# Reading an edge's rank in the sort of a two-layer GNN kernel: one maximum over the tiles from PSUM in place of a product and a sum

## The chip, the cores and the metric

The kernel runs on one core of a Trainium2 chip. The time is the device time of one execution in microseconds (us). The kernel before took 2813.38 us, the median of 3 runs (2811.25 to 2818.18).

## The reference

There are 6250 nodes with 512 features and 106250 edges (`src`, `dst`, `edge_weight`). Two message passing layers run one after the other:

```
h = relu(layernorm(x));  x = x + segment_sum(h[dst] * w, src) @ W0.T
h = relu(layernorm(x));  x = x + relu(segment_sum((h @ W1)[dst] * w, src))
```

The sum over edges goes by the source node. In both layers the kernel multiplies the nodes by the weights first (`support`), and then gathers and sums rows of the product. For the sum it wants the edges ordered by the tile of 128 nodes that their source lies in; there are 49 tiles. Only this ordering, the sort, is touched by the change.

## The kernel before, in words

**Stages.** Edges are loaded as 125 partitions x 850 columns. The first 135 us make a one-hot of every edge's tile (`onehot`, f16, 49 values for each edge), count edges by tile, and work out where each tile begins. Then comes the sort, then two gather-and-sum loops, one for each layer, which take most of the span. Layer 0's dense part (layer norm, transposes, product with W0) is spread over the first stages: two node tiles (a "slot" each) in every block of the sort.

**The sort.** It goes over 17 blocks of 50 edge columns (`sort_step`, b = 0 to 16, and a last step without new ranks), in 5 groups of 10 columns each. Blocks 0 and 1 are written out, blocks 2 to 13 are a hardware loop of 6 rounds with two blocks each, blocks 14 to 16 and the last step are written out. In a step b, TensorE makes ranks for block b (two groups ahead) and permutes block b-1.

For a group of 10 columns:

- TensorE, `rank` (L746, L750): a matmul of the f16 triangle `before` with 490 columns of the one-hot, and ten small matmuls (49 columns) that add what stands in earlier columns and blocks. In PSUM there is then, for each of 125 x 10 edges and each of 49 tiles, the number that this edge would have in that tile. Two PSUM banks are used in turn (4 and 5), so `rank` waits until VectorE has read the bank two groups back (`ranked_done`).
- VectorE, `rank` (L1018, L1022): multiplies these 490 numbers by the one-hot, which leaves the edge's own tile, into `ranked`, and sums over the 49 tiles into `place`.
- VectorE, `places` (L1027 to L1038), once per block: converts 50 places to integers, splits each into a row and a column by shifts and masks, and converts both to float.
- VectorE, `operands` (L1047, L1050, L1053): for the block before, compares the columns and rows with `iota` to make the two operands of the permutation; it waits for the permutation two groups back (`permuted`).
- ScalarE, `weigh` (L1323): ten activations per group, which put the edge weights into the operand. It waits for L1047.
- TensorE, `permute` (L762): ten f32 matmuls per group, which put each edge in its place in PSUM. It waits for L1053 and for `weigh`.
- ScalarE, `units` (L1311, L1313): copies a finished block from PSUM, one block later; GpSimd (L570) then scatters it to DRAM with 13 indirect DMAs.
- ScalarE's queue zeroes a block's one-hot by a DMA once it was read (`zero_onehot`, which waits for `ranked_done`).

In groups 0 and 2 of each block all engines also do their part of a slot: TensorE 4 transposes (L635) and 4 f32 matmuls with 512 columns (L644), VectorE statistics of one tile (L883, L885, L876, L878), ScalarE the normalization and two copies. The order of an engine's work is that of the code, and semaphores are its only ties to the others. The loops of TensorE, VectorE, ScalarE, GpSimd and SyncE are separate.

The whole sort shares only its start (tables made before) and its end (all scatters landed, then the table is read back) with its neighbours.

Of the kernel before, what the change touches and what calls it, by code (L numbers as in the profile page):

```python
# [33 lines left out]
F32 = mybir.dt.float32  # L34
F16 = mybir.dt.float16
I32 = mybir.dt.int32
ACT = mybir.ActivationFunctionType
AX = mybir.AxisListType
DVE = mybir.EngineType.DVE

P = 128
# [6 lines left out]
TILES = -(-NODES // P)  # L48
LAST = NODES - (TILES - 1) * P
EP = 125  # L50
EC = EDGES // EP
BC = 50
BLOCKS = EC // BC
GC = 10
GROUPS = BC // GC
# [4 lines left out]
UNIT_LOG = 2  # L60
# [28 lines left out]
TABLE_ROWS = 3 * ZW * P // UROW  # L89
TW = TILES + 1  # L90
MASKS = 6
assert EP * EC == EDGES and BLOCKS * BC == EC and GROUPS * GC == BC
assert EARLY + BT * BLOCKS == TILES + 1 and EARLY % 4 == 0 and 2 * COUNTING + 4 <= BLOCKS
assert COUNTING + 3 + (UCOLS + 1) // 2 == EARLY
assert EP * BC // UNIT + TILES <= 2048
assert BODY % U == 0 and SPAN == 6 * H and PARTS == 4 and 2 * BODIES + 1 == TILES and SPREAD_CHUNKS <= CHUNKS
assert OH % 2 == 0 and ZW % ZR == 0 and SPILL + BLOCKS * BLOCK_UNITS <= TABLE_ROWS
assert EP * BC + TILES * (UNIT - 1) <= BLOCK_UNITS * UNIT and TCHUNKS * CHUNK_UNITS <= TABLE_ROWS
# [2 lines left out]
def build_gnn(nc, x, src, dst, edge_weight, w0, w1, out):  # L101
    with ExitStack() as ctx:
        def sb(name, shape, dt):
            return ctx.enter_context(nc.sbuf_tensor(name, shape, dt))

        def bcast(ap, axis, n):

            shape = list(ap.shape)
            shape.insert(axis, n)
            return ap.unsqueeze(axis).to_broadcast(shape)  # L110

        def sem(name):
            return ctx.enter_context(nc.semaphore(name))
# [15 lines left out]
        def carve(partitions, shape, dt):  # L129
            size = 1  # L130
            for n in shape:
                size *= n
            at, carved[0] = carved[0], carved[0] + size
            assert carved[0] <= U * D
            ap = row_ring[0:partitions, at:at + size]
            if dt != F32:
                ap = ap.bitcast(dt)
            if len(shape) == 2:
                ap = ap.rearrange("p (a b) -> p a b", a=shape[0])
            if len(shape) == 3:  # L140
                ap = ap.rearrange("p (a b c) -> p a b c", a=shape[0], b=shape[1])
            return ap
# [37 lines left out]
        edge_loc = carve(EP, [EC], I32)  # L180
        edge_tile = edge_loc.bitcast(F32)
        edge_pack = edge_src.bitcast(F32)
        place = sb("place", [EP, BC], F32)
        place_i = sb("place_i", [EP, BC], I32)
        prow_i = sb("prow_i", [EP, BC], I32)
        pcol_i = sb("pcol_i", [EP, BC], I32)
        prow = [sb(f"prow{h}", [EP, BC], F32) for h in range(2)]
        pcol = [sb(f"pcol{h}", [EP, BC], F32) for h in range(2)]
        ranked = [carve(EP, [GC, TILES], F32) for h in range(2)]
        col_count = sb("col_count", [P, BLOCKS, TW], F16)  # L190
        units_i = sb("units_i", [TILES, BLOCKS], I32)
        units_f = sb("units_f", [TILES, BLOCKS], F32)
# [24 lines left out]
        spill = sb("spill", [P, BLOCKS], F32)  # L217
        before = sb("before", [EP, EP], F16)
        pick = sb("pick", [EP, 2 * P - 1], F16)
        col_before = sb("col_before", [P, BC], F16)  # L220
        ones16 = sb("ones16", [P, 1], F16)
        ones32 = sb("ones32", [TILES, 1], F32)
# [41 lines left out]
        w0t_ready = sem("w0t_ready")  # L264
        w0_copied = sem("w0_copied")
        rank_ready = sem("rank_ready")
        ranked_done = sem("ranked_done")
        placed = sem("placed")
        place_steps = sem("place_steps")
        perm_steps = sem("perm_steps")  # L270
# [46 lines left out]
        fin_ready = sem("fin_ready")  # L317
        fin_stored = [sem(f"fin_stored{j}") for j in range(4)]

        FILLS = 14  # L320
        CONSTANTS = 17

        def wait_alone(eng, signal, value):


            if isinstance(value, int):
                eng.wait_ge(signal, value)
            else:
                value = eng.to_reg(value)
                eng.wait_ge(filled, FILLS)  # L330
                eng.wait_ge(signal, value)
# [195 lines left out]
        @block.gpsimd  # L527
        def _(pool):
            g = nc.gpsimd
            for buf, value in ((before, 1.0), (pick, 0.0), (col_before, 1.0), (ones16, 1.0), (ones32, 1.0),  # L530
                               (col_count, 0.0), (tile_before, 1.0), (tile_after_neg, -1.0),
                               (tile_chunks, float(CHUNK_UNITS)), (tile_same, 0.0), (ident, 0.0), (zeros, 0.0),
                               (eps, EPS)):
                g.memset(buf[:], value).then_inc(filled, 1)
# [16 lines left out]
            for buf in (tile_same, ident):  # L551
                g.affine_select(out=buf[:], in_=buf[:], compare_op=ALU.not_equal, fill=1.0, base=0,
                                pattern=[[1, buf.shape[1]]], channel_multiplier=-1).then_inc(constants, 1)

            g.affine_select(out=pick[:], in_=pick[:], compare_op=ALU.not_equal, fill=1.0, base=-(P - 1),
                            pattern=[[1, 2 * P - 1]], channel_multiplier=0).then_inc(constants, 1)
            pool.wait_ge(constants, 12)


            g.memset(col_before[64:65, :], float(UNIT)).then_inc(constants, 1)  # L560
# [65 lines left out]
        def _(pe):  # L626
# [113 lines left out]
            def rank(b, h, gr):  # L740
                no = (GROUPS * h + gr) % 2
                group = b * GROUPS + gr
                if not isinstance(b, int) or group >= 2:
                    pe.wait_ge(ranked_done, group - 1)
                at = bank[4 + no]
                mm(at[0:EP, 0:GC * TILES], before[:], onehot[:, bass.ds(group * GC * TILES, GC * TILES)],  # L746
                   start=True, stop=False)
                for i in range(GC):
                    k = gr * GC + i
                    last = mm(at[0:EP, i * TILES:(i + 1) * TILES], col_before[:, k:k + 1].to_broadcast([P, EP]),  # L750
                              col_count[:, bass.ds(b, 1), 0:TILES].rearrange("p a t -> p (a t)"),
                              start=False, stop=(i == GC - 1))
                last.then_inc(rank_ready, 1)
# [99 lines left out]
        def _(dve):  # L853
# [160 lines left out]
            def rank(b, h, gr):  # L1014
                no = (GROUPS * h + gr) % 2
                group = b * GROUPS + gr
                dve.wait_ge(rank_ready, group + 1)
                v.tensor_tensor(ranked[no][:], bank[4 + no][0:EP, 0:GC * TILES].rearrange("p (k t) -> p k t", k=GC),  # L1018
                                onehot[:, bass.ds(group * GC * TILES, GC * TILES)]
                                .rearrange("p (k t) -> p k t", k=GC), ALU.mult).then_inc(ranked_done, 1)  # L1020
                dve.wait_ge(ranked_done, group + 1)
                v.tensor_reduce(place[:, gr * GC:(gr + 1) * GC], ranked[no][:], AX.X, ALU.add).then_inc(placed, 1)  # L1022

            def places(b, h):

                dve.wait_ge(placed, b * GROUPS + GROUPS)
                v.tensor_copy(place_i[:], place[:]).then_inc(place_steps, 1)  # L1027
                dve.wait_ge(place_steps, b * 5 + 1)
                v.tensor_scalar(prow_i[:], place_i[:], UNIT_LOG, P - 1, ALU.logical_shift_right, ALU.bitwise_and)\
                    .then_inc(place_steps, 1)  # L1030
                v.tensor_scalar(pcol_i[:], place_i[:], 7 + UNIT_LOG, UNIT_LOG, ALU.logical_shift_right,
                                ALU.logical_shift_left).then_inc(place_steps, 1)
                dve.wait_ge(place_steps, b * 5 + 3)
                v.scalar_tensor_tensor(out=pcol_i[:], in0=place_i[:], scalar=UNIT - 1, in1=pcol_i[:],
                                       op0=ALU.bitwise_and, op1=ALU.bitwise_or).then_inc(place_steps, 1)
                v.tensor_copy(prow[h][:], prow_i[:]).then_inc(place_steps, 1)
                dve.wait_ge(place_steps, b * 5 + 5)
                v.tensor_copy(pcol[h][:], pcol_i[:]).then_inc(prep, 1)  # L1038
                dve.wait_ge(prep, b + 7)

            def operands(b, h, gr):
                no = (GROUPS * h + gr) % 2
                group = b * GROUPS + gr
                c = bass.ds(group * GC, GC)
                if not isinstance(b, int) or group >= 2:
                    dve.wait_ge(permuted, group - 1)
                v.tensor_tensor(perm_col[no], bcast(iota[0:EP, 0:COLS], 1, GC),  # L1047
                                bcast(pcol[h][:, gr * GC:(gr + 1) * GC], 2, COLS), ALU.is_equal)\
                    .then_inc(perm_steps, 1)
                v.tensor_tensor(perm_row[no], bcast(iota[0:EP, :], 1, GC),  # L1050
                                bcast(prow[h][:, gr * GC:(gr + 1) * GC], 2, P), ALU.is_equal)
                dve.wait_ge(perm_steps, group + 1)
                v.tensor_tensor(perm_val[no][:, :, 0, :], perm_col[no], bcast(edge_pack[:, c], 2, COLS), ALU.mult)\  # L1053
                    .then_inc(perm_ready, 1)
# [136 lines left out]
        def _(act):  # L1191
# [134 lines left out]

            def zero_onehot(b):

                wait_alone(act, ranked_done, b * GROUPS + GROUPS)
                act.dma_start(acc[:, bass.ds(b * ZW, ZW)].rearrange("p (z w) -> p z w", z=ZR), zeros_wide)\  # L1330
                    .then_inc(onehot_zeroed, 16)

# [128 lines left out]
```

## Time and profile before

| | |
|---|---|
| median of 3 runs | 2813.38 us |
| the profiled execution, its own time | 2817.27 us |
| its span (first to last instruction) | 2815.4 us |
| TensorE, matmuls, busy over the span | 86% |
| VectorE busy | 80% |
| GpSimd busy | 68% |
| ScalarE busy | 20% |
| the sort on TensorE | 134.4 to some 546 us |
| the two gather loops | from 576 us to the end |

Busy shares are means over stages; what a change inside the sort is worth is read from the sort's own stretch. "Idle before" in a row is the time its engine stood still ahead of it, with what released it. `PE` is TensorE's matmul side and `PEld` its weight loads, `DVE` VectorE, `ACT` ScalarE, `POOL` GpSimd.

### The profile page before, as it was taken

Reading aid. Unit: us, or ns where it says so; the run is one execution under the profiler, and the core shown is the slowest. Engines: PE = TensorE matmul, PEld = TensorE weight load, DVE = VectorE, ACT = ScalarE, POOL = GpSimd, SP = SyncE. Lnnn points to the kernel's source line nnn. Section 1 sums busy time; section 2 is a strip of 40 time slices with the busy share of each in tenths; the row PEclk is TensorE's granted clock in tenths of the full one; section 3 lists DMA queues with packets and bytes.
Section 4 is the critical chain, followed back from the end, with each engine's and each line's share of the span. In section 5 each row is a group of like instructions: output and inputs, shape, how many; then the busy total and the mean of one; then the engine's idle time right before and its main releaser. Section 6 shows DMA issues by size and latency. Waiting matters only on the chain.

```text
span 2815.4 us, 38948 instructions
## 1 busy us (share of the span) xinstructions
PE 2414.4 (86%) x7439; PEld 1046.7 (37%) x7439; DVE 2260.0 (80%) x4586; ACT 555.9 (20%) x1926; POOL 1901.0 (68%) x1997
## 2 busy tenths in 40 slices
PE   5899999778899989889989987888888888888887
PEld 2477778523333333333333332222222222222222
DVE  7789999667878888788888876777887777778776
ACT  2366666501111111111111120000000000000000
POOL 1025555667777777777777756777777777777775
PEclk9899999889999999999999999999999999999999
DMA  4222222167777787777778766777777777777776
GB/s 127 89 73 69 70 74 65 43 194 242 243 241 241 242 246 241 240 251 243 242 242 243 244 205 197 230 230 230 232 232 231 230 230 229 229 230 229 229 231 190
DMA packets 212320, 564.47 MB, mean 200 GB/s; under 512 B 41855, under 2 KB 55764, under 8 KB 212274
## 3 DMA queue, kind: packets, MB, share of 16 engines
q0 software_dynamic: 146272, 457.16, 54.4%
q1 hardware_dynamic: 40810, 70.49, 7.8%
q10 hardware_dynamic: 25192, 36.27, 3.6%
q8 instruction: 20, 0.33, 0.1%
q14 instruction: 26, 0.21, 0.0%
HBM read 499.04 MB, written 54.07 MB: 196 GB/s over the span
## 4 chain that ended last, share of the span: by engine, by line
PE 35%; issue 24%; DVE 18%; POOL 11%; DMA 8%; DVEq 2%; ACT 1%; POOLq 0%; ACTq 0%; SPq 0%
PE bank L806 28%; POOL row_ring L584 11%; DMA row_ring<-support,staged_index 7%; PE bank L644 4%; DVE work L1097 3%; DVE acc L1105 2%; DVE work L1053 2%; DVE acc L906 2%; DVE work L1047 2%; DVE row_ring L1018 1%; DVE stats L876 1%; DVEq L1109 1%; PE bank L762 1%; POOL sorted_units L570 1%; DVE place L1022 1%
## 5 line engine op out<-in xcount | busy, mean ns | idle before, releaser
L584 POOL DMA_INDIRECT row_ring<-support,staged_index x1740 | 1664.9, 957 | 565.4 <-issue 499.3
L806 PE MATMUL bank<-row_ring,work 128*128 128x512 f32 x3480 | 1754.8, 618 | 311.3 <-DVE work L1097 160.4
L1105 DVE TENSOR_TENSOR acc<-bank,acc 128x512 f32 x1740 | 1203.0, 691 | 447.2 <-PE bank L806 393.0
L806 PEld LDWEIGHTS bank<-row_ring,work 128*128 128x128 f32 x3480 | 577.7, 190 | 1427.1 <-DVE work L1097 777.2
L1097 DVE TENSOR_SCALAR work<-iota,local_row,weight 128x128 f32<-128x128 f32 x1752 | 648.6, 371 | 1.2 <-issue 1.1
L1369 ACT COPY staged_index<-row_index 128x3 int32 (+1 forms) x584 | 111.9, 193 | 1733.0 <-PE bank L806 1727.4
L570 POOL DMA_INDIRECT sorted_units<-unit_out,dest_now x221 | 227.5, 1030 | 305.0 <-ACT dest_now L1313 242.4
L644 PE MATMUL bank<-wt,hidt 128*128 128x512 f32 (+1 forms) x784 | 383.7, 603 | 1.1 <-ACT hidt L1210 0.9
L1323 ACT ACTIVATE work<-work,row_ring 125x52 f32<-125x52 f32 x850 | 203.8, 324 | 91.9 <-DVE work L1047 91.8
L644 PEld LDWEIGHTS bank<-wt,hidt 128*128 128x128 f32 (+1 forms) x784 | 148.1, 194 | 170.9 <-issue 169.1
L762 PE MATMUL bank<-work 125*128 125x104 f32 x1700 | 205.8, 276 | 4.2 <-ACT work L1323 2.8
L762 PEld LDWEIGHTS bank<-work 125*128 125x128 f32 x1700 | 198.9, 192 | 20.6 <-issue 16.1
L1050 DVE TENSOR_TENSOR work<-iota,prow 125x1280 f32<-125x1280 f32 x85 | 127.1, 1495 | 0.0
L1203 ACT ACTIVATE hid<-xin,nmr,rstd 128x512 f32<-128x512 f32 (+1 forms) x98 | 79.7, 813 | 156.9 <-DVE nmr L885 144.2
L876 DVE BATCH_NORM_STATS2 stats<-xin 128x6 f32<-128x512 f32 (+1 forms) x98 | 67.5, 689 | 5.8 <-DMA xin<-in_x 4.1
L635 PE MATMUL bank<-ident,hid 128*128 128x128 f32 x392 | 61.3, 279 | 6.5 <-ACT hid L1203 6.5
L750 PEld LDWEIGHTS bank<-col_count,col_before 128*125 128x125 f16 x850 | 62.9, 138 | 6.6 <-issue 1.1
L1219 ACT COPY sup<-bank 128x512 f32<-128x512 f32 (+1 forms) x98 | 56.3, 574 | 39.7 <-PE bank L644 39.7
L635 PEld LDWEIGHTS bank<-ident,hid 128*128 128x128 f32 x392 | 47.0, 145 | 40.7 <-issue 31.5
L1018 DVE TENSOR_TENSOR row_ring<-bank,acc 125x490 f32<-125x490 f32 x85 | 56.1, 660 | 6.5 <-PE bank L750 5.0
L1047 DVE TENSOR_TENSOR work<-iota,pcol 125x520 f32<-125x520 f32 x85 | 58.7, 691 | 2.9 <-PE bank L762 2.9
L750 PE MATMUL bank<-col_count,col_before 128*125 (+1 forms) x850 | 60.5, 214 | 0.0
(118 smaller groups left out, 590.5 us busy)
## 6 DMA issues: line engine op xcount, KB each, us to landing
row_ring<-support,staged_index POOLq DMA_INDIRECT x1740, 3.7
xin<-in_x SPq DMA_DIRECT2D x96, 256.0 KB, 3.4
support<-sup ACTq DMA_DIRECT2D x96, 256.0 KB, 3.5
x<-xin SPq DMA_DIRECT2D x48, 256.0 KB, 3.7
xin<-x SPq DMA_DIRECT2D x48, 256.0 KB, 4.2
out<-xin SPq DMA_DIRECT2D x48, 256.0 KB, 3.9
acc<-zeros ACTq DMA_DIRECT2D x17, 612.5 KB
sorted_units<-unit_out,dest_now POOLq DMA_INDIRECT x221
```

What stands on the lines that cost most here:

```text
L570: g.indirect_dma_start(table, bass.IndirectOffsetOnAxis(ap=dest_now[h][:, u:u + 1], axis=0), unit_out[h][:, u * UNIT:(u + 1) * UNIT, :].re ...
L584: g.indirect_dma_start(rows[j][:], None, support[ly.n], bass.IndirectOffsetOnAxis(ap=staged_index[:, j:j + 1], axis=0))\
L644: part = mm(bank[2 + j % 2][0:n, :], hidt[j % 2][:, q * P:q * P + n], wt[d.n][:, q, :], start=(q == 0), stop=(q == KB - 1))
L750: last = mm(at[0:EP, i * TILES:(i + 1) * TILES], col_before[:, k:k + 1].to_broadcast([P, EP]), col_count[:, bass.ds(b, 1), 0:TILES].rearra ...
L762: last = mm(bank[6 + h][:, 0:REC * COLS], perm_row[no][:, i, :], perm_val[no][:, i, :, :].rearrange("p v c -> p (v c)"), start=(gr == 0 an ...
L806: mm(bank[4 + j % 4][:], sel[:, j, :], rows[j][:], start=True, stop=True).then_inc(ly.summed, 1)
L1047: v.tensor_tensor(perm_col[no], bcast(iota[0:EP, 0:COLS], 1, GC), bcast(pcol[h][:, gr * GC:(gr + 1) * GC], 2, COLS), ALU.is_equal)\
L1050: v.tensor_tensor(perm_row[no], bcast(iota[0:EP, :], 1, GC), bcast(prow[h][:, gr * GC:(gr + 1) * GC], 2, P), ALU.is_equal)
L1097: v.tensor_scalar(sel[:, j, :], iota[:], local_row[:, bass.ds(c, 1)], weight[:, bass.ds(c, 1)], ALU.is_equal, ALU.mult).then_inc(ly.sel_re ...
L1105: v.tensor_tensor(at, bank[4 + j % 4][:], at, ALU.add).then_inc(ly.added, 1)
L1323: last = a.activation(perm_val[no][:, i, 1, :], perm_col[no][:, i, :], ACT.Copy, scale=edge_w[:, bass.ds(group * GC + i, 1)])
L1369: a.copy(staged_index[:, h * H:(h + 1) * H], row_index[:, bass.ds(first, H)]).then_inc(ly.index_staged, 1)
```

## The change

TensorE adds 8192 to the number that stands at the edge's own tile: a further matmul per group, of `own` (f16, 8192 on the diagonal) with the same 490 columns of the one-hot. All ranks are below 8192, so that one maximum over the 49 tiles, read from PSUM, picks the edge's own number plus 8192. VectorE's product with the one-hot (L1018) is gone, and the reduction (L1022) reads PSUM and writes integers. In `places` the first conversion is gone and the last two are one of twice the width. The mark is left in: the row's mask drops it, and the column comes out 64 too large, so `operands` compares with `iota` from column 64 on. What waited for `ranked_done` (TensorE's next use of the bank, the zeroing of the one-hot) now waits for `placed`. GpSimd fills `own` among the constants at the start, one memset and one affine_select more.

```diff
+MATCH = 8192
+MATCH_COL = MATCH >> 7
...
+            g.affine_select(out=own[:], in_=own[:], compare_op=ALU.not_equal, fill=float(MATCH), base=0,
+                            pattern=[[1, EP]], channel_multiplier=-1).then_inc(constants, 1)
...
-                    pe.wait_ge(ranked_done, group - 1)
+                    pe.wait_ge(placed, group - 1)
                 at = bank[4 + no]
                 mm(at[0:EP, 0:GC * TILES], before[:], onehot[:, bass.ds(group * GC * TILES, GC * TILES)],
                    start=True, stop=False)
+
+                mm(at[0:EP, 0:GC * TILES], own[:], onehot[:, bass.ds(group * GC * TILES, GC * TILES)],
+                   start=False, stop=False)
...
                 dve.wait_ge(rank_ready, group + 1)
-                v.tensor_tensor(ranked[no][:], bank[4 + no][0:EP, 0:GC * TILES].rearrange("p (k t) -> p k t", k=GC),
-                                onehot[:, bass.ds(group * GC * TILES, GC * TILES)]
-                                .rearrange("p (k t) -> p k t", k=GC), ALU.mult).then_inc(ranked_done, 1)
-                dve.wait_ge(ranked_done, group + 1)
-                v.tensor_reduce(place[:, gr * GC:(gr + 1) * GC], ranked[no][:], AX.X, ALU.add).then_inc(placed, 1)
+                v.tensor_reduce(place_i[:, gr * GC:(gr + 1) * GC],
+                                bank[4 + no][0:EP, 0:GC * TILES].rearrange("p (k t) -> p k t", k=GC),
+                                AX.X, ALU.max).then_inc(placed, 1)
...
                 dve.wait_ge(placed, b * GROUPS + GROUPS)
-                v.tensor_copy(place_i[:], place[:]).then_inc(place_steps, 1)
-                dve.wait_ge(place_steps, b * 5 + 1)
-                v.tensor_scalar(prow_i[:], place_i[:], UNIT_LOG, P - 1, ALU.logical_shift_right, ALU.bitwise_and)\
-                    .then_inc(place_steps, 1)
-                v.tensor_scalar(pcol_i[:], place_i[:], 7 + UNIT_LOG, UNIT_LOG, ALU.logical_shift_right,
+                v.tensor_scalar(split_i[:, 0, :], place_i[:], UNIT_LOG, P - 1, ALU.logical_shift_right,
+                                ALU.bitwise_and).then_inc(place_steps, 1)
+                v.tensor_scalar(split_i[:, 1, :], place_i[:], 7 + UNIT_LOG, UNIT_LOG, ALU.logical_shift_right,
                                 ALU.logical_shift_left).then_inc(place_steps, 1)
-                dve.wait_ge(place_steps, b * 5 + 3)
-                v.scalar_tensor_tensor(out=pcol_i[:], in0=place_i[:], scalar=UNIT - 1, in1=pcol_i[:],
+                dve.wait_ge(place_steps, b * 4 + 2)
+                v.scalar_tensor_tensor(out=split_i[:, 1, :], in0=place_i[:], scalar=UNIT - 1, in1=split_i[:, 1, :],
                                        op0=ALU.bitwise_and, op1=ALU.bitwise_or).then_inc(place_steps, 1)
-                v.tensor_copy(prow[h][:], prow_i[:]).then_inc(place_steps, 1)
-                dve.wait_ge(place_steps, b * 5 + 5)
-                v.tensor_copy(pcol[h][:], pcol_i[:]).then_inc(prep, 1)
-                dve.wait_ge(prep, b + 7)
+                dve.wait_ge(place_steps, b * 4 + 3)
+                v.tensor_copy(split[h][:], split_i[:]).then_inc(place_steps, 1)
+                dve.wait_ge(place_steps, b * 4 + 4)
...
-                v.tensor_tensor(perm_col[no], bcast(iota[0:EP, 0:COLS], 1, GC),
+                v.tensor_tensor(perm_col[no], bcast(iota[0:EP, MATCH_COL:MATCH_COL + COLS], 1, GC),
...
-                wait_alone(act, ranked_done, b * GROUPS + GROUPS)
+                wait_alone(act, placed, b * GROUPS + GROUPS)
```

## Rows read from the trace of the kernel before

**Rows 1.** The first line of the page.

```profile
span 2815.4 us, 38948 instructions
```

**Rows 2.** The chain of work, in order of time: start us, us, what; blocks 14 and 15.

```profile
464.06 3.43 PE bank L644 x8
467.50 2.21 PE bank L762 x20
```

**Rows 3.** Busy time by stretch (block 1; loop; blocks 14, 15; block 16), clock, DMA, GB/s.

```profile
154.43:177.83 23.40, 23.14 (x181) 18.80 (x180) 22.60 (x40) 16.53 (x60) 0.00 (x0) 1.00 0.26 84
177.83:462.62 284.79, 278.83 (x2148) 226.90 (x2148) 273.02 (x469) 194.50 (x720) 158.45 (x156) 1.00 0.24 73
462.62:508.59 45.97, 45.97 (x359) 37.59 (x360) 44.66 (x75) 31.14 (x118) 28.67 (x26) 1.00 0.18 54
508.59:524.92 16.33, 16.33 (x116) 12.16 (x114) 14.84 (x19) 11.27 (x45) 10.21 (x10) 1.00 0.20 59
```

**Rows 4.** Who waited, over the loop: us in total, times, longest.

```profile
PE bank L746 <- DVE row_ring L1018: 6.2, 12, 0.8
```

**Rows 5.** TensorE at a loop round's end: start, us, operation, idle before.

```profile
317.41 2.45 PE L762 MATMUL bank<-work 125*128 125x104 f32 x20
320.61 0.42 PE L746 MATMUL bank<-acc,before 125*125 x1 [0.75 <-DVE row_ring L1018]
```

**Rows 6.** TensorE's matmuls over one step of block 14, outside the loop.

```profile
479.50 0.37 PE L746 MATMUL bank<-acc,before 125*125 125x490 f16 x1
479.71 0.71 PE L750 MATMUL bank<-col_count,col_before 128*125 128x49 f16 x10
480.26 2.46 PE L762 MATMUL bank<-work 125*128 125x104 f32 x20
482.55 0.37 PE L746 MATMUL bank<-acc,before 125*125 125x490 f16 x1
```

**Rows 7.** TensorE's weight loads around that last matmul.

```profile
482.46 0.14 PEld L746 LDWEIGHTS bank<-acc,before 125*125 125x125 f16 x1
482.55 0.80 PEld L750 LDWEIGHTS bank<-col_count,col_before 128*125 128x125 f16 x10
```

**Rows 8.** VectorE's groups of `rank` over the loop: count, busy us, mean ns.

```profile
L1022 DVE TENSOR_REDUCE place<-row_ring 125x10 f32<-125x490 f32 x61 | 40.5, 664 | 2.1
L1018 DVE TENSOR_TENSOR row_ring<-bank,acc 125x490 f32<-125x490 f32 x60 | 39.7, 662 | 1.3
```

**Rows 9.** TensorE's sequencer at the loop's back-edge (L783), same round as rows 5.

```profile
L783 PEldq COMPARE_BRANCH  x1: 207/207/207, 317.8 to 317.8; - x1
```

**Rows 10.** VectorE from a round's last conversion to the next round's first `rank`.

```profile
316.69 0.29 DVE L1027 CAST place_i<-place 125x50 int32<-125x50 f32 x1
319.78 0.67 DVE L1018 TENSOR_TENSOR row_ring<-bank,acc 125x490 f32<-125x490 f32 x1
```

**Rows 11.** Block 0: TensorE's third `rank`, the clock after it, block 1's first.

```profile
139.36 0.67 PE L746 MATMUL bank<-acc,before 125*125 125x490 f16 x1 [3.22 <-DVE row_ring L1018]
139.40:145.90 6.50, 6.50 (x20) 3.85 (x21) 4.12 (x9) 0.59 (x1) 0.00 (x0) 0.50 0.08 31
154.43 0.42 PE L746 MATMUL bank<-acc,before 125*125 125x490 f16 x1
```

**Rows 12.** The sort's end: VectorE, then GpSimd's first and last scatter of blocks 15, 16.

```profile
525.12 0.70 DVE L1047 TENSOR_TENSOR work<-iota,pcol 125x520 f32<-125x520 f32 x1 [1.55 <-PE bank L762]
527.75 0.30 DVE L1027 CAST place_i<-place 125x50 int32<-125x50 f32 x1
528.08 0.19 DVE L1029 TENSOR_SCALAR prow_i<-place_i 125x50 int32<-125x50 int32 x1
528.97 0.70 DVE L1047 TENSOR_TENSOR work<-iota,pcol 125x520 f32<-125x520 f32 x1
533.08 1.44 POOL L570 DMA_INDIRECT sorted_units<-unit_out,dest_now  x1 [3.77 <-ACT dest_now L1313]
566.47 0.96 POOL L570 DMA_INDIRECT sorted_units<-unit_out,dest_now  x1 [0.30 <-issue]
```

More of the change, by code:

```diff
@@ L94 @@
 assert COUNTING + 3 + (UCOLS + 1) // 2 == EARLY
-assert EP * BC // UNIT + TILES <= 2048
+assert EP * BC // UNIT + TILES <= 2048 and BLOCK_UNITS * UNIT <= MATCH and MATCH_COL + COLS <= P
 assert BODY % U == 0 and SPAN == 6 * H and PARTS == 4 and 2 * BODIES + 1 == TILES and SPREAD_CHUNKS <= CHUNKS
@@ L182, in build_gnn @@
         edge_pack = edge_src.bitcast(F32)
-        place = sb("place", [EP, BC], F32)
         place_i = sb("place_i", [EP, BC], I32)
[L185 to L189, printed above, removed]
+        split_i = sb("split_i", [EP, 2, BC], I32)
+        split = [sb(f"split{h}", [EP, 2, BC], F32) for h in range(2)]
+        prow = [split[h][:, 0, :] for h in range(2)]
+        pcol = [split[h][:, 1, :] for h in range(2)]
         col_count = sb("col_count", [P, BLOCKS, TW], F16)
@@ L219, in build_gnn @@
         pick = sb("pick", [EP, 2 * P - 1], F16)
+        own = sb("own", [EP, EP], F16)
         col_before = sb("col_before", [P, BC], F16)
@@ L266, in build_gnn @@
         rank_ready = sem("rank_ready")
-        ranked_done = sem("ranked_done")
         placed = sem("placed")
@@ L318, in build_gnn @@
         fin_stored = [sem(f"fin_stored{j}") for j in range(4)]
-        FILLS = 14
-        CONSTANTS = 17
+        FILLS = 15
+        CONSTANTS = 18
         def wait_alone(eng, signal, value):
@@ L529, in _ @@
             g = nc.gpsimd
-            for buf, value in ((before, 1.0), (pick, 0.0), (col_before, 1.0), (ones16, 1.0), (ones32, 1.0),
+            for buf, value in ((before, 1.0), (pick, 0.0), (own, 0.0), (col_before, 1.0), (ones16, 1.0), (ones32, 1.0),
                                (col_count, 0.0), (tile_before, 1.0), (tile_after_neg, -1.0),
@@ L553, in _ @@
                                 pattern=[[1, buf.shape[1]]], channel_multiplier=-1).then_inc(constants, 1)
+            g.affine_select(out=own[:], in_=own[:], compare_op=ALU.not_equal, fill=float(MATCH), base=0,
+                            pattern=[[1, EP]], channel_multiplier=-1).then_inc(constants, 1)
             g.affine_select(out=pick[:], in_=pick[:], compare_op=ALU.not_equal, fill=1.0, base=-(P - 1),
                             pattern=[[1, 2 * P - 1]], channel_multiplier=0).then_inc(constants, 1)
-            pool.wait_ge(constants, 12)
+            pool.wait_ge(constants, 13)
             g.memset(col_before[64:65, :], float(UNIT)).then_inc(constants, 1)
```

## The prediction

> **What bounds the kernel now.** The page first gives the span, 2815.4 us [rows 1]; the profiled execution's own time is 2817.27 us, 1.9 us more, and the median of the runs is 2813.38 us. I work out a difference in the profile's own time and add it to the median. Nothing outside the sort is touched but the constants at the start, so I read the sort alone, by the chain of waits and then by stretches.
>
> In the blocks written out at the sort's end the chain is TensorE alone: products and permutations one behind the other [rows 2]. In the table by stretch two numbers stand side by side [rows 3]. Blocks 14 and 15 take 45.97 us, and TensorE's matmuls are busy for all 45.97 us of it: 22.98 us a block is what TensorE's own work takes. The 12 blocks of the loop take 284.79 us, 23.73 us each, and TensorE is busy 278.83 us: it waits a little in each block. VectorE is busy 273.02 of the 284.79 us. The waits say who holds whom: in all 12 blocks TensorE's first rank matmul waits for VectorE's product L1018 [rows 4], and at a round's end the gap is from 319.7 us (317.41 us and 2.29 us for ten permutation matmuls) to 320.61 us, 0.9 us [rows 5, 6]. So VectorE sets the loop, but with TensorE only 0.75 us a block behind it (23.73 - 22.98). That is the core of the case: what VectorE gives up can bring 0.75 us a block and no more, and TensorE gets more work.
>
> **What the change takes from VectorE.** For each group the product L1018, 0.662 us; the reduction L1022, 0.664 us, stays [rows 8]. At the end of a block the first conversion goes, 0.33 us (527.75 to 528.08 us), and of the last two conversions one, some 0.2 us, while the one left is twice as wide, which I put at 0.1 us: 0.4 us of the 1.22 us from 527.75 to 528.97 us [rows 12]. Together some 5 x 0.66 + 0.4 = 3.7 us a block. VectorE then needs about 20 us of a 24 us block and falls off the path.
>
> The trace has no reduction from PSUM into integers. Its nearest rows are the same reduction from SBUF (0.664 us) and a product over the same 490 PSUM elements (0.662 us) [rows 8]. From below I bound it by nothing, as it must read 490 elements as both of these do: 0.66 us. From above by both together, 1.33 us. I take 0.66 us, where both rows are. With 3.7 us a block to spare, even the upper end would leave VectorE's sum at 23.4 us, just under TensorE's; but not without a wait, see the rivals.
>
> **What it adds to TensorE.** One matmul of f16 with 490 columns per group. The same form, L746, takes from its start to the next matmul's start 479.71 - 479.50 = 0.21 us, of unrounded 0.206 us at most places (490 columns at 2.4 GHz are 0.204 us; the granted clock is 1.00 in these stretches) [rows 3, 6]. Its weights are loaded beside other work: L746's load starts at 482.46 us, while the permutation still streams, and the loads for L750 start at 482.55 us, at the same moment as L746's matmul [rows 7]. `own`'s load will lie the same way beneath `before`'s matmul, so I charge 0.206 us and nothing for the load. Bounds: 0.204 us if all is hidden, 0.206 + 0.14 = 0.35 us if the whole load record stands exposed.
>
> Here a rule of the Trainium skill speaks against the change. "TensorE: Matmul & The Clock Gate", section "The mechanism", says that a weight load overlaps with a running matmul only when it goes to other row groups of the array; `before` and `own` both use 125 rows. The same page's section on LDWEIGHTS gives P/1.2 ns, by which 125 columns would cost an estimated 104 ns more per group. Rows 7 disagree as far as this form goes: the load of all 128 rows for L750 runs beside the matmul with 125 rows, and the pace of 0.21 us has no room for it.
>
> TensorE's block is then 22.98 + 5 x 0.206 = 24.01 us, longer than the 23.73 us that the loop takes now.
>
> **The waits that move.** `placed` takes the place of `ranked_done`. It comes at the end of one instruction of 0.66 us where the product of 0.66 us ended, so TensorE gets its bank as early as before. The tightest place is the start of a round. VectorE resumes 0.2 us after the permutation of group 2, makes operands for 2.63 us (525.12 to 527.75 us) [rows 12], then 3.09 us of conversions, loop turn and statistics (316.69 to 319.78 us) [rows 10] less 0.4 us, then the reduction, 0.66 us, and some 0.16 us to TensorE: 6.3 us. TensorE has two steps of 3.05 us (482.55 - 479.50) [rows 6] with two more matmuls, 6.5 us. It fits with 0.2 us to spare; a block without a loop turn has some 0.5 us more. TensorE's own loop turn costs nothing: its sequencer branches at 317.8 us, when the last permutation has just begun, 1.9 us ahead of its end [rows 5, 9]. Queued behind the waiting `rank` are the slot and the permutation, so every delay there would hit all.
>
> ScalarE's `weigh` hangs on L1047, which comes earlier; it stays hidden behind TensorE. The zeroing DMA waits for the fifth `placed`, as early as the product before it within 0.7 us, and nobody waits for it before the sort's end. `own`'s memset and selection on GpSimd come in the first 6 us, when the engines still wait for the edges' DMA: nothing; were that cover gone, some 0.5 us.
>
> **The sum.** Block 0 begins with a wait of VectorE for a DMA that holds TensorE at its third `rank` (idle 3.22 us, to 139.36 us) [rows 11], so the first two added matmuls are hidden. The granted clock is at half (0.50) from there to about 146 us, after this idle time [rows 11]. If this stretch keeps its length, the added matmul in it only pushes other work to the full clock; if it does not, it costs 0.2 us more. I charge 0.206 us as well. From there to the end of the permutation of block 15's group 2 (524.92 us) TensorE makes 5 + 5 + 60 + 10 + 3 = 83 further ranks.
> - Added: 83 x 0.206 = +17.1 us.
> - Loop waits that go: 284.79 - 12 x 22.98 = -9.0 us [rows 3].
> - Block 1's wait: 23.40 - 22.98 = -0.4 us [rows 3].
> - Tail: at 525.12 us VectorE had waited for that permutation, and what follows is VectorE, ScalarE, and then 26 scatters of GpSimd from 533.08 to 567.4 us without a gap but their issue [rows 12]. Of this only the conversions get shorter: -0.4 us.
>
> Net +7.3 us: 2817.3 + 7.3 = 2824.6 us for the profiled execution, 2813.4 + 7.3 = 2820.7 us for the median, 0.26% slower. What comes after the sort only shifts.
>
> **The rivals.**
> 1. *The added load is not hidden*. For it: the load records of 0.14 us are there, and at L750 ten matmuls of 49 columns take 0.55 us, so 0.055 us each, more than their columns need: there the loads set the pace [rows 6, 7]. Against it: they do so only where a matmul is shorter than a load. Price 83 x 0.14 = +11.5 us beyond mine at the most: 2832 us; with half of it 2826 us.
> 2. *The wait on `placed` takes the place of the old one.* If the integer reduction from PSUM takes over 0.66 + 0.2 = 0.86 us, VectorE's way at a loop turn (6.3 us) passes TensorE's 6.5 us, and TensorE stands at each round's first `rank` again. At 1.33 us the stall is 0.5 us at a turn and near 0.2 us at the other blocks, some 6 us in all: 2827 us. Both rows nearest to it speak against.
> 3. *Faster: the added matmul finds room on TensorE.* Break-even is where it costs (9.0 + 0.4 + 0.4)/83 = 0.118 us a group. For it: in L750's stretch TensorE's columns stand idle behind loads for some 0.035 us of each 0.055 us, ten times a group, and busy TensorE records are modelled. If the extra matmul vanished there, all 83 would be free: -9.8 us, 2803.6 us. Against it: matmuls come one after the other in the rows, and L746 takes its full 0.21 us ahead of just this stretch.
>
> **How the numbers follow.** About 0.3% (8.4 us) is what a measurement of this kernel can tell from no change. My forecast has 0.73, and its own error (0.002 us a group is nothing, the half clock 0.2 us, a leftover wait at loop turns up to 1 us, and the median's own scatter of 2 to 3 us) puts about a third of it over 8.4 us. Rival 1 has 0.11, rival 2 0.10, both mostly over the bound; rival 3 0.06. Slower by over 0.3%: 0.24 + 0.20 = 0.44. Within: 0.49 + 0.01 = 0.50. Faster: 0.06. The range goes from 2815, the sum less the scatter and a credit of a few us unseen, to 2829, which takes in rival 2 and the lower half of rival 1.
>
> **What would show it.** TensorE from one block's first L746 to the next 24.0 us in the loop and out of it alike, with the two 490-column matmuls 0.21 us each; no wait of L746 for VectorE but at a loop turn; VectorE idle 3 to 4 us a block, waiting for the permutation; the reduction at 0.66 us. The sort's end shifted by 7 us and all after it by the same. A block of 23.0 us would show rival 3, a pace over 0.25 us of either matmul rival 1, a gap ahead of the first `rank` of each block rival 2.

## The result, and the profile after

The changed kernel takes 2821.44 us (median of 11 runs, 2818.32 to 2822.84) against 2814.77 us before (median of 11 runs, 2811.25 to 2818.18). The ratio is 1.0022, 95% interval 1.0013 to 1.0031: 0.2% slower, beyond its own interval and inside the 0.3% that the prediction took as its bound. The forecast was +7.3 us; the medians differ by 6.7 us.

The first lines of the page after. The span answers to [rows 1]:

```profile
span 2820.2 us, 38966 instructions
...
PE 2434.0 (86%) x7524; PEld 1065.7 (38%) x7524; DVE 2196.3 (78%) x4467; ACT 557.0 (20%) x1926; POOL 1938.3 (69%) x1999
```

VectorE is busy 64 us less than before (2260.0 to 2196.3 us), TensorE 20 us more (2414.4 to 2434.0 us), and the kernel is slower. The same four stretches as in [rows 3], by the same marks (start of a block's first `rank`; end of the permutation of block 15's group 2), in the columns of that view:

```profile
154.23:178.19 23.96, 23.96 (x188) 19.43 (x186) 19.65 (x34) 16.38 (x60) 0.00 (x0) 1.00 0.25 79
178.19:465.29 287.10, 287.10 (x2211) 232.77 (x2210) 230.70 (x385) 196.19 (x721) 189.29 (x156) 1.00 0.24 72
465.29:513.13 47.84, 47.84 (x370) 38.79 (x369) 37.71 (x60) 32.66 (x124) 32.68 (x26) 1.00 0.17 52
513.13:530.09 16.96, 16.96 (x119) 12.59 (x117) 10.83 (x14) 9.92 (x40) 12.31 (x10) 1.00 0.19 57
```

TensorE is now busy for every microsecond of every stretch, and the loop's blocks (287.10 / 12 = 23.93 us) last as long as the written-out ones (47.84 / 2 = 23.92 us). VectorE is busy 230.70 us of the loop's 287.10 us, 19.2 us a block. The waits of the stretch from 130 to 530 us (who for whom: us in total, times, longest) show the sides changed:

```profile
DVE work L1048 <- PE bank L768: 65.3, 28, 3.8
...
PE bank L749 <- DVE place_i L1024: 3.9, 1, 3.9
```

Before, TensorE waited for VectorE in every block of the loop [rows 4]. Now VectorE waits for the permutation, up to 3.8 us at a time (in the loop 48.8 us, 4.1 us a block), and TensorE's one wait is that in block 0, which was there before [rows 11]. The chain of waits from 250 to 300 us, grouped by line, is TensorE and nothing else:

```profile
by line: PE bank L768 45.7%; PE bank L647 29.2%; PE bank L756 11.9%; PE bank L638 4.8%; PE bank L752 4.6%; PE bank L749 4.5%
```

The added matmul is L752. TensorE's matmuls, and then its weight loads, in a step of block 15 (start, us, operation), to be held against [rows 6, 7]:

```profile
509.88 0.37 PE L749 MATMUL bank<-acc,before 125*125 125x490 f16 x1
510.09 0.37 PE L752 MATMUL bank<-acc,own 125*125 125x490 f16 x1
510.29 0.71 PE L756 MATMUL bank<-col_count,col_before 128*125 128x49 f16 x10
510.84 2.46 PE L768 MATMUL bank<-work 125*128 125x104 f32 x20
513.13 0.37 PE L749 MATMUL bank<-acc,before 125*125 125x490 f16 x1
...
509.79 0.14 PEld L749 LDWEIGHTS bank<-acc,before 125*125 125x125 f16 x1
509.88 0.14 PEld L752 LDWEIGHTS bank<-acc,own 125*125 125x125 f16 x1
```

The step is 513.13 - 509.88 = 3.25 us where it was 3.05 us, and the 0.2 us lie between L749 and L756. The record of `own`'s load starts with the matmul of `before` at 509.88 us and ends at 510.02 us, ahead of `own`'s matmul at 510.09 us.

The reduction, from PSUM into integers, takes 660 ns, against 664 ns from SBUF into floats [rows 8]:

```profile
L1024 DVE TENSOR_REDUCE place_i<-bank 125x10 int32<-125x490 f32 x85 | 56.0, 660 | 8.3 <-PE bank L756 8.3
```

The end of the sort, against [rows 12]: VectorE's last wait, its conversions, and GpSimd's first and last scatter of the last two blocks.

```profile
530.29 0.70 DVE L1048 TENSOR_TENSOR work<-iota,split 125x520 f32<-125x520 f32 x1 [3.37 <-PE bank L768]
...
532.92 0.30 DVE L1031 TENSOR_SCALAR split_i<-place_i 125x50 int32<-125x50 int32 x1
...
533.80 0.70 DVE L1048 TENSOR_TENSOR work<-iota,split 125x520 f32<-125x520 f32 x1
...
538.02 1.34 POOL L573 DMA_INDIRECT sorted_units<-unit_out,dest_now  x1 [3.53 <-ACT dest_now L1314]
...
571.31 0.96 POOL L573 DMA_INDIRECT sorted_units<-unit_out,dest_now  x1 [0.30 <-issue]
```

The last scatter ends at 572.3 us instead of 567.4 us, 4.8 us later, and what follows is as long as before: 2820.2 - 572.3 = 2815.4 - 567.4 = 2248 us.

### The profile page after: what moved, and what is told of

Its sections match the earlier page's. It is cut to its first block, busy times and chain, and to the rows that moved or that the text cites. A ratio compares the mean times of both kernels' runs of the same rounds, so it can differ in the third digit from the quotient of the medians.

```text
span 2820.2 us, 38966 instructions
## 1 busy us (share of the span) xinstructions
PE 2434.0 (86%) x7524; PEld 1065.7 (38%) x7524; DVE 2196.3 (78%) x4467; ACT 557.0 (20%) x1926; POOL 1938.3 (69%) x1999
## 4 chain that ended last, share of the span: by engine, by line
PE 49%; issue 19%; POOL 12%; DVE 8%; DMA 7%; DVEq 2%; ACT 1%; POOLq 0%; ACTq 0%; SPq 0%
PE bank L812 30%; POOL row_ring L587 12%; PE bank L647 9%; DMA row_ring<-support,staged_index 6%; PE bank L768 6%; DVE work L1098 3%; DVE acc L1106 2%; PE bank L756 2%; DVEq L1110 1%; PE bank L638 1%; POOL sorted_units L573 1%; DVE acc L912 1%; PE bank L749 1%; PE bank L752 1%; DVEq L1106 1%
## 5 line engine op out<-in xcount | busy, mean ns | idle before, releaser
L812 PEld LDWEIGHTS bank<-row_ring,work 128*128 128x128 f32 x3480 | 586.3, 191 | 1413.5 <-DVE work L1098 763.6
L573 POOL DMA_INDIRECT sorted_units<-unit_out,dest_now x221 | 264.4, 1196 | 273.0 <-ACT dest_now L1314 205.9
L1051 DVE TENSOR_TENSOR work<-iota,split 125x1280 f32<-125x1280 f32 x85 | 126.1, 1483 | 0.0
L1048 DVE TENSOR_TENSOR work<-iota,split 125x520 f32<-125x520 f32 x85 | 59.4, 699 | 69.8 <-PE bank L768 69.5
L756 PEld LDWEIGHTS bank<-col_count,col_before 128*125 128x125 f16 x850 | 62.9, 138 | 12.2 <-issue 0.4
L1211 ACT COPY hidt<-bank 128x512 f32<-128x512 f32 (+1 forms) x98 | 56.9, 580 | 37.1 <-PE bank L638 36.9
L1024 DVE TENSOR_REDUCE place_i<-bank 125x10 int32<-125x490 f32 x85 | 56.0, 660 | 8.3 <-PE bank L756 8.3
```

Of the source, the lines that this page charges most:

```text
L573: g.indirect_dma_start(table, bass.IndirectOffsetOnAxis(ap=dest_now[h][:, u:u + 1], axis=0), unit_out[h][:, u * UNIT:(u + 1) * UNIT, :].re ...
L812: mm(bank[4 + j % 4][:], sel[:, j, :], rows[j][:], start=True, stop=True).then_inc(ly.summed, 1)
L1051: v.tensor_tensor(perm_row[no], bcast(iota[0:EP, :], 1, GC), bcast(prow[h][:, gr * GC:(gr + 1) * GC], 2, P), ALU.is_equal)
```

## The experiments

The two engines' work was changed one at a time. The runs of one group of kernels share a chip and its runs of the kernel before; these had medians of 2822.54 us (e1 to e4), 2819.52 us (e5, e6) and 2818.56 us (e7 to e9). So ratios are compared, not times, and beside them the length of the loop's 12 blocks, which hardly scatters (after: 287.10 us in both of its profiles). The times in the expectations count from the first pair, 2814.77 us before and 2821.44 us after, and are to be read as differences from these.

| kernel | TensorE's matmuls over 490 columns per group | VectorE per group | loop, 12 blocks | ratio to before, 95% interval |
|---|---|---|---|---|
| before | 1 | product, sum | 284.79 us | 1 |
| after | 2 | maximum | 287.10 us | 1.0022 (1.0013 to 1.0031) |
| e9, after again | 2 | maximum | 287.10 us | 1.0022 (1.0013 to 1.0031) |
| e1, mark folded in | 1 | maximum | 275.34 us | 0.9963 (0.9949 to 0.9977) |
| e8, e1 again | 1 | maximum | 275.35 us | 0.9962 (0.9949 to 0.9976) |
| e2, before + matmul | 2 | product, sum | 288.62 us | 1.0023 (1.0014 to 1.0032) |
| e3, mark twice | 3 | maximum | 299.49 us | 1.0089 (1.0074 to 1.0105) |
| e4, mark in halves | 1 + 2 halves | maximum | 287.46 us | 1.0029 (1.0018 to 1.0041) |
| e5, e1 + product | 1 | product, maximum | 283.00 us | 0.9998 (0.9989 to 1.0007) |
| e6, maximum twice | 2 | 2 maxima | 289.25 us | 1.0038 (1.0024 to 1.0051) |
| e7, e1 + late product | 1 | maximum, product | 276.02 us | 0.9968 (0.9957 to 0.9980) |

### e1: VectorE's part alone

`before` has zeros on its diagonal, and `own` has nothing but its diagonal. So the mark can stand in `before`, and one matmul does both:

```diff
+            pool.wait_ge(constants, 5)
+            g.affine_select(out=before[:], in_=before[:], compare_op=ALU.not_equal, fill=float(MATCH), base=0,
+                            pattern=[[1, EP]], channel_multiplier=-1).then_inc(constants, 1)
...
-                mm(at[0:EP, 0:GC * TILES], own[:], onehot[:, bass.ds(group * GC * TILES, GC * TILES)],
-                   start=False, stop=False)
```

> The mark sits on the diagonal of `before` (8192 there, in place of 0), so that one matmul makes rank and mark: VectorE has the work of after, TensorE that of before. Theory (VectorE sets the loop before, TensorE's own 22.98 us is next; the added matmul is the loss): every block of the sort takes 22.9 to 23.0 us, the loop waits of 9.0 us, block 1's 0.4 us and the tail's 0.4 us go and nothing is paid: 2805 us against 2815 before, 0.35% faster. Rival (the added matmul of after costs nothing and the loss comes from elsewhere, for example the moved wait): no faster than after, 2821 us. Rival (the loop's pace is set by something other than VectorE): 23.7 us a block in the loop, 2814 us.

Measured: ratio 0.9963, 10 us under before. Its stretches (block 1, the loop, blocks 14 and 15):

```profile
154.69:177.64 22.95, 22.95 (x181) 18.77 (x181) 19.23 (x33) 16.63 (x60) 0.00 (x0) 1.00 0.26 85
177.64:452.98 275.34, 275.34 (x2150) 225.07 (x2149) 228.71 (x385) 195.10 (x720) 178.41 (x156) 1.00 0.25 76
452.98:498.77 45.79, 45.79 (x361) 37.43 (x360) 37.58 (x60) 32.45 (x122) 30.73 (x26) 1.00 0.17 54
```

The loop's blocks go from 23.73 to 22.94 us, the written-out ones from 22.98 to 22.89 us. So VectorE did set the loop before, its relief is worth 9.5 us in the loop, and the moved wait costs at most the 0.05 us by which the loop's blocks are longer than the written-out ones. The written-out blocks' 22.98 us, which the prediction took for TensorE's own work, held another 0.09 us that went with VectorE's relief.

### e2: TensorE's part alone

The kernel before, with one more matmul per group whose weights are zeros (`pick` is zero in its first 125 columns), so that it adds nothing:

```diff
                 mm(at[0:EP, 0:GC * TILES], before[:], onehot[:, bass.ds(group * GC * TILES, GC * TILES)],
                    start=True, stop=False)
+                mm(at[0:EP, 0:GC * TILES], pick[:, 0:EP], onehot[:, bass.ds(group * GC * TILES, GC * TILES)],
+                   start=False, stop=False)
```

> The kernel before with one more matmul of the same form per group, with zeros as weights, which adds nothing to the ranks: TensorE has the work of after, VectorE that of before. Theory (whichever engine has more work sets the block): TensorE 24.0 us against VectorE's 23.3 to 23.7, so 24.0 to 24.1 us a block, 2822 to 2824 us, after's time with the tail's 0.4 us back. Rival (the two engines' work adds up along the chain of waits): 23.7 + 1.0 = 24.7 us a block, 2832 us. Rival (the matmul hides): 2815 us.

Measured: ratio 1.0023, and in the loop (us, then busy PE, PEld, DVE, ACT, POOL):

```profile
177.64:466.26 288.62, 288.14 (x2210) 232.97 (x2209) 274.09 (x469) 194.46 (x720) 161.94 (x156) 1.00 0.24 72
```

24.05 us a block: TensorE's new work and VectorE's old work do not add up, the longer of the two sets the block. VectorE, still with 274 us, nearly kept pace. Therefore the after kernel, whose VectorE has 230.70 us, gains 1.5 us in the loop over this one and not more.

### e3: the mark made twice

```diff
-            g.affine_select(out=own[:], in_=own[:], compare_op=ALU.not_equal, fill=float(MATCH), base=0,
+            g.affine_select(out=own[:], in_=own[:], compare_op=ALU.not_equal, fill=float(MATCH // 2), base=0,
...
+                mm(at[0:EP, 0:GC * TILES], own[:], onehot[:, bass.ds(group * GC * TILES, GC * TILES)],
+                   start=False, stop=False)
```

> After with the mark made by two matmuls of 4096 each. Theory (each added 490-column matmul costs its columns, 0.206 us, 83 times): 24.95 us a block, 2821.4 + 17.1 = 2838.5 us. Rival (the load is not hidden, 0.06 to 0.14 us each on top): 2843 to 2850 us. Rival (a matmul finds room): under 2830 us.

Measured: ratio 1.0089. In the loop:

```profile
181.32:480.81 299.49, 299.49 (x2270) 240.98 (x2269) 230.99 (x385) 197.28 (x723) 186.56 (x156) 1.00 0.23 69
```

24.96 us a block, and (299.49 - 287.10) / 60 = 0.2065 us for each added matmul, what the prediction charged. No room was found for it and no load stood exposed. 83 of them are 17.1 us; the ratio's 1.0089 - 1.0022 = 0.67% is 19 us, within the two intervals.

### e4: the mark in two halves

```diff
-                mm(at[0:EP, 0:GC * TILES], own[:], onehot[:, bass.ds(group * GC * TILES, GC * TILES)],
-                   start=False, stop=False)
+                for part in range(2):
+                    w = GC * TILES // 2
+                    mm(at[0:EP, part * w:(part + 1) * w], own[:],
+                       onehot[:, bass.ds(group * GC * TILES + part * w, w)], start=False, stop=False)
```

> After with the mark's matmul cut into two of 245 columns: the same columns, one more weight load and one more instruction per group. Theory (loads are hidden under a matmul that is longer than they are): 0.20 to 0.22 us for both halves together, 23.9 to 24.0 us a block, 2821 to 2822 us. Rival (a load to the same rows of the array waits for the running matmul): 0.06 to 0.14 us more per group, 2826 to 2833 us.

Measured: ratio 1.0029, its interval overlapping that of after. The ratios alone would not tell 0 from the lower end of the rival; the loop does:

```profile
180.22:467.68 287.46, 287.46 (x2270) 237.37 (x2269) 230.76 (x385) 196.25 (x721) 189.71 (x156) 1.00 0.24 72
```

(287.46 - 287.10) / 60 = 0.006 us per group for one more load of 125 columns. The rival wanted 0.06 us at least.

### e5: the old product back, ahead of the maximum

```diff
                 dve.wait_ge(rank_ready, group + 1)
+                v.tensor_tensor(ranked[no][:], bank[4 + no][0:EP, 0:GC * TILES].rearrange("p (k t) -> p k t", k=GC),
+                                onehot[:, bass.ds(group * GC * TILES, GC * TILES)]
+                                .rearrange("p (k t) -> p k t", k=GC), ALU.mult)
```

> The kernel with the mark on the diagonal of `before` (one rank matmul), with VectorE's old product of 490 elements put back ahead of the maximum, its result unused: VectorE has 3.3 us a block more again, TensorE the work of before. Theory (VectorE sets the loop before by its sum): the loop's blocks go back to 23.3 us (23.73 less 0.4 us that the conversions stay shorter), the written-out blocks stay at 22.98 us: some 2809 us, 4 to 5 us over the folded kernel. Rival (what went from the path was the wait between product and sum, not VectorE's sum of work): as the folded kernel.

Measured: ratio 0.9998, 10 us over e1 instead of 4 to 5. The loop is 283.00 us, 23.58 us a block, where 23.3 us was expected. This missed, and the trace says why. VectorE and TensorE at the end of a plain block, and VectorE's waits over the loop:

```profile
290.50 0.70 DVE L1050 TENSOR_TENSOR work<-iota,split 125x520 f32<-125x520 f32 x1 [0.77 <-PE bank L767]
...
293.13 0.29 DVE L1033 TENSOR_SCALAR split_i<-place_i 125x50 int32<-125x50 int32 x1
...
296.08 0.66 DVE L1026 TENSOR_REDUCE place_i<-bank 125x10 int32<-125x490 f32 x1
...
290.30 0.37 PE L750 MATMUL bank<-acc,before 125*125 x1
...
296.89 0.42 PE L750 MATMUL bank<-acc,before 125*125 x1 [0.33 <-DVE place_i L1026]
...
DVE work L1050 <- PE bank L767: 9.0, 12, 0.8
```

VectorE stands idle for 0.75 us in every block, so its sum of work is not the limit; before, it had no such wait in the loop. Both engines wait for each other once per block: the permutation of group 2 ends at 290.3 us, VectorE makes operands, converts places, does the statistics, the product and the maximum, and only then, at 296.7 us, TensorE may start its first `rank`. It needed 6.59 us for what TensorE's own two steps do in 6.1 us. In this kernel `placed` comes behind two instructions on PSUM, while before, `ranked_done` came behind one.

### e6: the maximum made twice in the changed kernel

```diff
                 dve.wait_ge(rank_ready, group + 1)
+                v.tensor_reduce(spare[no][:], bank[4 + no][0:EP, 0:GC * TILES].rearrange("p (k t) -> p k t", k=GC),
+                                AX.X, ALU.max)
```

> After with every maximum made twice, the first into a buffer nobody reads: the reading of a group takes 1.32 us in place of 0.66 us. This prices the rival of the late `placed`. Theory (0.2 us to spare at a loop turn, some 0.5 us at other blocks): TensorE waits some 0.45 us at each of the 6 loop turns and about nothing elsewhere, 24.4 us for those blocks, 2 to 3 us in all: 2824 us. Rival (VectorE's slack is a sum over the block, 4 us): no waits, 2821.4 us. Rival (each late group hits TensorE): 0.66 us x 83 = 55 us, 2876 us.

Measured: ratio 1.0038. The first `rank` of a round (TensorE, start, us, idle before), and the loop:

```profile
322.88 0.42 PE L750 MATMUL bank<-acc,before 125*125 x1 [0.20 <-DVE place_i L1027]
...
178.05:467.30 289.25, 288.19 (x2210) 233.02 (x2209) 263.31 (x445) 197.06 (x720) 188.49 (x156) 1.00 0.24 72
```

The loop is 2.15 us longer than after's (289.25 - 287.10). Of this 0.37 us are at each of the 5 loop turns inside it (24.30 us for those blocks against 23.93 us; the row's 0.20 us counts from a modelled end), where 0.45 us was expected: the changed kernel has 0.66 - 0.37 = 0.3 us to spare there, close to the 0.2 us of the prediction. The other blocks take 23.97 us, 0.04 us more. The ratio says 4.5 us over after, and its own interval alone is nearly 4 us to each side.

### e7: the product back, behind the maximum

```diff
                                 AX.X, ALU.max).then_inc(placed, 1)
+                if not isinstance(b, int) or group >= 2:
+                    dve.wait_ge(spare_done, group - 1)
+                v.tensor_tensor(ranked[no][:], edge_w[:, 0:GC * TILES].rearrange("p (k t) -> p k t", k=GC),
+                                edge_w[:, 0:GC * TILES].rearrange("p (k t) -> p k t", k=GC), ALU.mult).then_inc(spare_done, 1)
```

> As the folded kernel with a product of 490 elements put back on VectorE, but behind the maximum and on SBUF data, so that it delays no `placed`. VectorE has the same 3.3 us a block more as in e5. The theory formed after e5 (there VectorE stood idle 0.75 us a block and the pace was set by the way from the permutation of group 2 through operands, conversions, statistics, product and maximum back to TensorE's first rank): that way is shorter by 0.65 us here and falls under TensorE's 6.1 us at a plain block, over it by some 0.2 us at a loop turn: 22.9 to 23.1 us at plain blocks, 23.1 to 23.4 us at turns, some 5 us under e5, ratio to before 0.997 to 0.9985. Rival (VectorE's sum of work is the limit, as first forecast for e5): 23.4 to 23.6 us at every block, as e5, ratio 0.9998.

Measured: ratio 0.9968. In the loop:

```profile
179.66:455.68 276.02, 275.75 (x2151) 225.10 (x2149) 263.45 (x445) 194.42 (x720) 208.27 (x155) 1.00 0.25 75
```

VectorE is busy 263.45 us here, as in e5 (264.74 us), and the loop takes 276.02 instead of 283.00 us: plain blocks 22.94 us, those with a turn 23.10 us. A product of as many elements in another place costs 0.7 us in the loop over e1 instead of 7.7 us. It reads SBUF where e5's read PSUM, but the place in memory is not what cost e5 its time: within a block TensorE's steps beside e5's product are as long as in e1 (3.05 us), and all of the difference lies at the first `rank`. The sum of VectorE's work was not what bound e5; its place ahead of `placed` was.

### e8 and e9: the folded kernel and after, side by side

> The folded kernel once more, beside after on the same chip. Theory: TensorE's own 22.9 us a block, 0.35% under before, 0.6% under after (83 matmuls of 0.206 us). Rival: the first measurement was scatter, 0.9985 or more.

> After once more, beside the folded kernel on the same chip: 1.0022 of before, blocks of 23.9 us.

Measured: 2807.39 us (5 runs) and 2825.07 us (11 runs) against 2818.56 us before on the same chip; ratios 0.9962 and 1.0022, both as the first time. The folded kernel beats both others: 0.38% under before and 17.7 us under after. By the prices above, 83 x 0.206 = 17.1 us of these are the matmuls that it leaves out.

## Why the prediction came out, point by point

- **What bounds the loop.** Shown by e1: with VectorE relieved and nothing added the loop lost 9.5 us. The step was right that VectorE set the loop, with TensorE close behind.
- **TensorE's own block.** 22.98 us was mis-sized by 0.09 us. The table by stretch showed TensorE busy for all of the 45.97 us [rows 3], but its records end late (they are modelled) and can cover short stalls: the first step of a block was 0.05 us longer and the second 0.03 us longer than in e1's written-out blocks of 22.89 us, where only VectorE has less to do. That these are waits for VectorE is inferred from this; no row shows them. The forecast for a block after the change, 24.01 us, came out as 23.93 us.
- **The added matmul.** 0.206 us each, shown by e3 (0.2065 us) and by the rows of after.
- **What VectorE gives up.** Its busy time in the loop fell by (273.02 - 230.70) / 12 = 3.5 us a block (forecast 3.7), and at the sort's end 1.22 us from the first conversion to the next operands became 533.80 - 532.92 = 0.88 us, 0.34 us less (forecast 0.4). VectorE waits 4.1 us a block for the permutation (forecast 3 to 4).
- **Its load**, that of the added matmul. Hidden, shown by e4 (0.006 us for one more load and one more instruction) and by the load's row at 509.88 us. The rule of the Trainium skill cited in the prediction ("TensorE: Matmul & The Clock Gate", section "The mechanism") does not hold for this form: both loads go to the same 125 rows, and the second ran beside the first one's matmul. Rival 1 falls.
- **The moved wait.** Rival 2 falls for this kernel: the reduction took 0.66 us, and no `rank` waited at a loop turn. e6 shows where it would have begun, at 0.3 us more. Its price was too high: for a reading of 1.33 us the prediction put some 6 us, with near 0.2 us at the blocks without a turn, and e6's loop lost 2.15 us, with 0.04 us at those blocks.
- **Rival 3**, a matmul that finds room, falls by e2 and e3.
- **The sum, term by term** (profiled executions): loop +2.3 us (forecast 60 x 0.206 - 9.0 = +3.3), block 1 +0.6 (+0.6), blocks 14 and 15 +1.9 (+2.1), block 16 +0.6 (+0.6), the tail from 524.92 to 533.08 us against 530.09 to 538.02 us -0.2 (-0.4). Together +5.2 against +6.2 us: the size of TensorE's own block made the forecast 1.2 us too high (loop, blocks 14 and 15), the tail 0.2 us too low.
- **Block 0.** Forecast +1.0 us. In this pair of profiles it took, from the third `rank` to block 1's first, 154.23 - 139.45 = 14.78 us against 15.07 us before, -0.3 us: a miss. The granted clock explains it. This window of after is at half clock, as [rows 11] were before:

```profile
139.50:143.60 4.10, 4.10 (x18) 3.05 (x19) 2.20 (x6) 0.59 (x1) 0.00 (x0) 0.50 0.13 48
```

  Half clock ended at 143.7 us here and at 146.0 us before, so 2.3 us less of the work ran at half speed, which gives back half of it, 1.15 us. The whole block 0 in before, in after and in e9, the second profile of after (the number after POOL's is the mean granted clock):

```profile
139.36:154.43 15.07, 15.07 (x80) 9.21 (x80) 9.55 (x25) 3.71 (x7) 0.00 (x0) 0.78 0.14 50
...
139.45:154.23 14.78, 14.78 (x84) 9.46 (x85) 6.25 (x18) 4.03 (x7) 0.00 (x0) 0.85 0.15 57
...
140.12:156.08 15.96, 15.96 (x85) 9.92 (x85) 6.26 (x18) 4.04 (x7) 0.00 (x0) 0.79 0.14 51
```

  At nearly the clock of before (0.79 and 0.78), e9 takes 0.9 us more. Length times granted clock says the same for both: 15.07 x 0.78 = 11.8 us before, 14.78 x 0.85 = 12.6 us and 15.96 x 0.79 = 12.6 us after. e3, with a third matmul, comes to 16.85 x 0.81 = 13.6 us. So the added matmuls do cost 0.9 us in block 0, near the forecast, and how long half clock lasts scatters from one execution to the next.

So the profiled pair differs by 4.8 us and the medians by 6.7 us (interval 3.7 to 8.7 us). Of the 1.9 us between, some 1.2 us are block 0's clock: by e9's profile the sort, from the third `rank` to the end of the last scatter, is 5.9 us longer than before (433.97 against 428.07 us). The last 0.8 us are not traced to a place. The stage after the sort, which the change doesn't touch, took from 2247.4 us (e2) to 2255.0 us (e4, e5) in the profiled executions, so one pair of profiles can't settle it. By its terms the change costs 5.2 + 0.9 = 6.1 us, and the forecast of 7.3 us was 1.2 us too high, for the most part because of TensorE's own block. That it came within 0.6 us of the medians is in part luck.

## What to carry to other kernels

Before giving work of one engine to another, read how far behind the other one is: here 0.8 us a block could be had (23.73 - 22.94), and the price was 1.03 us. When an operand of a matmul has free places (the zero diagonal of a triangle), an additional term may be put into it for nothing, which turned a loss of 0.2% into a gain of 0.4%. And an engine's slack is not its idle sum: where two engines wait for each other once per block, work put ahead of the signal that the other one waits for cost 7.7 us over the loop (e5), as much work behind it 0.7 us (e7).

## What the runs showed of the hardware

- A maximum over 490 f32 elements read from PSUM and written as int32 took 660 ns, a sum over as many from SBUF written as f32 664 ns, so source, type and operation together changed nothing worth naming. Leaving out the separate conversion was worth 0.3 us a block [rows 12].
- Two matmuls of 490 f16 columns with different weights, one behind the other in one PSUM region, keep 0.206 us each; two of 245 columns take 0.212 us together. At 49 columns the pace is 0.055 us, where the long ones' pace would give 0.021 us; that the loads set it, as rival 1 had it, no run tests.
- TensorE's loop turn cost it nothing: its branch came 1.9 us ahead of the end of its queued permutation [rows 5, 9], and in after, blocks with and without a turn took 23.92 to 23.93 us alike. Before, where VectorE set the pace, blocks with a turn took 24.0 us and those without 23.6 us.
- In e1 blocks with a turn took 22.97 us beside 22.89 us for a written-out one. This may be VectorE's way again: by e6 it has 0.3 us to spare against TensorE's 6.5 us, so an estimate of it is 6.2 us, and in e1 TensorE's two steps are 6.1 us. No run tests it alone.
